# Fewer dense tiles and a limit of three gathers in flight in a two-layer graph network

### Which function is being tuned?

```python
# layer 0 (GINE-like)
h = relu(layernorm(x))
agg = segment_sum(h[src] + edge_attr, dst)
h = relu(agg @ W1 + b1) @ W2 + b2
x = x + batchnorm(h)
# layer 1 (two GCN convolutions, enorm = deg^-1/2[src] * deg^-1/2[dst])
h = relu(layernorm(x))
h = relu(segment_sum((h @ W1)[src] * enorm, dst) + b1)
h = relu(segment_sum((h @ W2)[src] * enorm, dst) + b2)
x = x + graphnorm(h)
```

### What was edited?

The dense tiles go from 60, 74 and 74 to 56, 68 and 68, so that more groups are gathered: a pass has 167 groups, and those from `QG = (128 * D * 17 - 1024) // 1280` on are gathered. That is 73, 53 and 53 groups in place of 66, 42 and 42, and 722, 522 and 522 gathers in place of 652, 412 and 412. Tiles built in all go from 76 to 70. The gathers signal one of three semaphores in turn, and a gather waits until the third one ahead of it has landed. The waits for steps stay, worked out anew by `step_paces` from the new order.

```diff
+AHEAD = 3
-DENSE = (60, 74, 74)
+DENSE = (56, 68, 68)
...
-        d_gat = [sem(f"d_gat{i}") for i in range(NSLOT)]
+        d_gat = [sem(f"d_gat{i}") for i in range(AHEAD)]
...
-        gat_sum, count = {}, [0] * NSLOT
+        gat_first, n_gat = {}, 0
...
             for i, n in enumerate(pl["gats"]):
-                slot = (pl["g0"] + i) % NSLOT
-                count[slot] += 16 * shape(pl["groups"][n])[1]
-                gat_sum[k, n] = count[slot]
+                gat_first[k, n] = n_gat
+                n_gat += shape(pl["groups"][n])[1]
...
-                        pe.wait_ge(d_gat[slot], gat_sum[k, v])
+                        for m in range(gat_first[k, v] + nt - 1, gat_first[k, v] + nt - 1 - min(nt, AHEAD), -1):
+                            pe.wait_ge(d_gat[m % AHEAD], 16 * (m // AHEAD + 1))
...
+                m = gat_first[k, pl["gats"][i]] + t
                 if pl["paces"][i][t] > 0:
                     pool.wait_ge(p_step, pl["n0"] + pl["paces"][i][t])
+                if m >= AHEAD:
+                    pool.wait_ge(d_gat[m % AHEAD], 16 * (m // AHEAD))
                 pool.indirect_dma_start(
                     out=gbuf(slot)[0:parts, t, :], out_offset=None, in_=tables[k],
-                    in_offset=bass.IndirectOffsetOnAxis(ap=idx, axis=0)).then_inc(d_gat[slot], 16)
+                    in_offset=bass.IndirectOffsetOnAxis(ap=idx, axis=0)).then_inc(d_gat[m % AHEAD], 16)
```

### What did one profiled run look like?

The page is one execution under the profiler, slowest core; times in us unless marked ns, Lnnn a source line. Parts: engine busy times, 40 slices in busy tenths (PEclk is TensorE's granted clock), DMA queues, the critical chain, the costliest instruction groups (busy, mean ns, idle before and its releaser), DMA issues.

```text
span 2896.0 us, 68963 instructions
## 1 busy us (share of the span) xinstructions
PE 2559.6 (88%) x27009; PEld 2354.6 (81%) x27009; DVE 1546.6 (53%) x3976; ACT 1409.2 (49%) x3517; POOL 1721.0 (59%) x1537
## 2 busy tenths in 40 slices
PE   1398899899888998994899999999998999999996
PEld 0286777777777777783799999999998999999996
DVE  9797888788888887885333433433421111111112
ACT  7486788788788787885634434434410000000001
POOL 5676677667767676751355555555516555655652
PEclk9998999999999999996899999999999999999998
DMA  3464555555555555553756556556566666566654
GB/s 113 108 174 136 153 158 163 137 162 165 167 137 162 161 146 155 162 155 124 215 191 210 167 194 213 168 193 212 170 233 202 206 203 199 202 208 201 203 200 148
DMA packets 328360, 505.15 MB, mean 174 GB/s; under 512 B 271167, under 2 KB 274560, under 8 KB 300896
## 3 DMA queue, kind: packets, MB, share of 16 engines
q1 hardware_dynamic: 264400, 295.04, 31.4%
q10 hardware_dynamic: 15120, 130.06, 11.8%
q0 software_dynamic: 48512, 75.52, 11.8%
HBM read 357.59 MB, written 142.90 MB: 173 GB/s over the span
## 4 chain that ended last, share of the span: by engine, by line
PE 70%; DVE 14%; ACT 5%; another core or an unknown queue 4%; issue 4%; DVEq 1%; DMA 1%; POOL 0%; SPq 0%; ACTq 0%; POOLq 0%
PE psum L1189 48%; PE psum L1165 7%; PE psum L1213 4%; DVE arena L1027 4%; PE psum L1206 3%; ACT arena L1308 2%; DVE arena L1037 2%; DVE arena L1053 2%; PE psum L1141 2%; ACT arena L1294 2%; PE psum L1284 1%; PE psum L1226 1%; PE psum L1230 1%; PE psum L1280 1%
## 5 line engine op out<-in xcount | busy, mean ns | idle before, releaser
L1391 POOL DMA_INDIRECT arena<-table,srcT x1470 | 1641.2, 1116 | 1019.2 <-PE psum L1189 701.2
L1189 PE MATMUL psum<-arena 128*128 128x193 bf16 (+1 forms) x20384 | 2061.4, 249 | 33.1 <-issue 19.6
L1189 PEld LDWEIGHTS psum<-arena 128*128 128x128 fp8e4 x20384 | 1785.2, 99 | 119.6 <-issue 46.6
L1308 ACT ACTIVATE arena<-psum 128x490 uint16<-128x490 f32 (+1 forms) x988 | 688.0, 697 | 549.0 <-PE psum L1165 470.3
L1027 DVE TENSOR_SCALAR arena<-iota,keyT,oddT 128x294 f16<-128x294 f16 x1976 | 639.3, 359 | 128.6 <-PE psum L1165 94.6
L1294 ACT ACTIVATE arena<-iota,modT 128x128 uint8<-128x128 f16 x1976 | 673.8, 393 | 9.1 <-issue 4.3
L1165 PE MATMUL psum<-arena 128*128 128x294 f16 x1976 | 573.0, 294 | 68.2 <-ACT arena L1294 33.7
L1371 ACT ACTIVATE cneg<-cst 128x1 f32<-128x1 f32 x25 | 5.1, 203 | 686.8 <-DVE arena L1114 686.8
L1165 PEld LDWEIGHTS psum<-arena 128*128 128x128 fp8e4 x1976 | 195.8, 99 | 135.2 <-issue 76.8
L1037 DVE SCALAR_TENSOR_TENSOR arena<-relT,iota 128x960 bf16<-128x960 f16 x248 | 283.1, 1142 | 0.0
L1053 DVE TENSOR_TENSOR arena<-arena 128x650 f32<-128x650 f32 x334 | 269.9, 808 | 7.6 <-issue 5.3
(11 more groups left out here) (235 smaller groups left out, 950.6 us busy)
## 6 DMA issues: line engine op xcount, KB each, us to landing
arena<-counts SPq DMA_DIRECT2D x132, 1568.0 KB, 8.0
counts<-arena ACTq DMA_DIRECT2D x76, 1568.0 KB
arena<-in_edge_attr_dram SPq DMA_DIRECT2D x166, 320.0 KB
arena<-table,srcT POOLq DMA_INDIRECT x1470
table<-arena SPq DMA_DIRECT2D x4, 1344.0 KB, 9.2
table<-arena ACTq DMA_DIRECT2D x24, 192.0 KB
table<-arena SPq DMA_DIRECT2D x4, 1008.0 KB, 8.4
arena<-in_x_dram SPq DMA_DIRECT2D x1, 3136.0 KB, 10.2
```

The lines of the kernel that those rows point to most:

```text
L1189: last = pe.matmul(ps_v[n % 2][0:PN, 0:xc], tile[0:PN, j, 0:PN], X[0:PN, j, 0:xc], start=(at == 0), stop=(at == J - 1))
L1308: act.activation(A2(slot)[0:PN, :, i // 2 * NWORD:i // 2 * NWORD + n_w], ps_b[at % NBANK][0:PN, 0:n_w * J].rearrange("p (x j) -> p j x", j=J),
L1391: pool.indirect_dma_start(out=gbuf(slot)[0:parts, t, :], out_offset=None, in_=tables[k], in_offset=bass.IndirectOffsetOnAxis(ap=idx, axis= ...
```

### How fast was the old version?

| | before |
|---|---|
| time, median of 3 | 2890.56 us (2887.88 to 2902.91) |
| the profiled execution: time / span | 2897.32 / 2896.0 us |
| busy: PE / PEld / DVE / ACT / POOL | 88 / 81 / 53 / 49 / 59% |
| dense matmuls L1189, in all | 20,384 (208 tiles) |
| matmuls of gathered groups L1213, in all | 1,476 |
| PE busy, 110 to 1330 us (pass 0) | 1074 of 1220 us |
| PE busy, 1520 to 2160 us (most of pass 1) | 635 of 640 us |
| PE busy, 2160 to 2840 us (most of pass 2) | 653 of 680 us |
| gathers of pass 1: first and last start | 1401.45 and 2116.84 us |
| gathers of pass 2: first and last start | 2171.45 and 2854.0 us |
| DMA share in pass 2 | 0.60 to 0.61 |

### What was expected?

TensorE was taken to bound all passes, GpSimd second. Savings of about 33 us each in passes 1 and 2 and 42 in pass 0, less row waits and 10 us for the new wait, gave about -75: 2815 us, range 2765 to 2890.

### Did it help?

Change in run time: +20.5%.

| | before | after |
|---|---|---|
| time, median | 2892.51 us (10 runs) | 3487.56 us (10 runs) |
| ratio after / before | | 1.2047, 95% interval 1.2015 to 1.2079 |
| profiled execution, span | 2896.0 us | 3496.6 us |
| TensorE busy / idle in the span | 2559.6 / 336 us | 2665.6 / 831 us |
| mean granted TensorE clock | 0.964 | 0.881 |

A forecast was written before the change was run, and what follows sets the result against it.

The forecast's parts named there:

- A dense tile taken out is time taken out, as long as the gathers keep up: All three passes: TensorE bounds them, so removing dense tiles saves their time; near -110 us with TensorE alone, 2780 us.
- -110 us: TensorE's sum: about 33 us less in each of passes 1 and 2, about 42 us less in pass 0.
- the 12 taken: Pass 0: each of four dense tiles removed with its build saves some 12 us, wait share included.
- GpSimd becomes the second limit: Gathers, all passes: 1.24 us each at best; pass 1 should just fit, pass 0 fits barely at 1134 of 1140 us.
- pass 2 gives back 20 to 30 us in waits for rows: Pass 2: 522 gathers need 668 to 700 us against 683 now, so TensorE waits 20 to 30 us for rows.
- 715 and some 700 were thought enough: Passes 1 and 2: 522 gathers at 1.28 us take 668 us, up to 700 when more meet S; pass 1 has 715.
- The wait for the third gather ahead: 10 us: GpSimd's new wait before each gather: binds only while a fetch of counts fills the DMA engines; 10 us allowed.
- the 3.7 us allowed for: At the densest, the wait for the third gather ahead comes 3.7 us after that gather's issue.
- The rival that was named: Passes 1 and 2: landings over 4 us under fetches set 1.45 us a gather, near 2940 us; slower by over 0.5%: 0.14.

### Why was the prediction wrong?

The main cause of the 20% is that GpSimd's gathers slow TensorE when many follow one another without a break, and both halves of the change make such runs. This is shown for passes 1 and 2, whose gathers take 215 and 248 us longer; pass 0, 172 us longer, is less clear. In the kernel before, with its tiles and gathers untouched, taking away only the pacing that breaks the runs made it 37% slower (ratio 1.367); with the fewer dense tiles, issuing only seven gathers of ten, and these spread evenly, took the time from 1.103 to 0.900 of the kernel before.

- *A dense tile taken out is time taken out, as long as the gathers keep up: -110 us for TensorE.* The step that failed is the one that took TensorE's time as independent of how densely GpSimd issues. The -110 us itself was, if anything, too little: with seven gathers of ten the smaller kernel is 294 us faster than the kernel before beside it (2642.94 against 2936.52 us), though that run also spares three gathers of ten. By the page of the kernel before, a tile's build is 7.5 us of matmuls (L1165, 573.0 us for 76 tiles), so that a tile of pass 0 with its build is 15.6 us and not the 12 taken, and the two builds that pass 1 is spared, which the sum left out, are 15 us. With all ten gathers, and no limit, the smaller kernel is 10.3% slower than the one before, although its matmuls on gathered rows stood idle only 41 us in all. TensorE hardly waited for the gathers; it was slowed while they ran.
- *GpSimd becomes the second limit, and pass 2 gives back 20 to 30 us in waits for rows.* A gather did take what was reckoned, 1.25 us from start to start at the densest, and that was the warning: gathers that need nearly the whole pass leave few breaks. Without the limit, pass 1's gathers took 838 us and pass 2's 829, where 715 and some 700 were thought enough. Number the gathers by their place in an unbroken run, which a gather continues if it starts within 0.36 us of the end of the one before it: the share of pass 2's gathers at the fourth or a later place went from 5% to 30% by the fewer tiles alone. At the sixth and seventh place TensorE stood idle 64% of the time there.
- *The wait for the third gather ahead: 10 us.* Mis-sized: alone it costs 8.2%, some 240 us. In part gathers land later than the 3.7 us allowed for: in the changed kernel, of 1,725 gathers with any landing signal on record, a tenth have the last recorded one over 6.2 us after their start, and 147 of 160 long waits with their signals on record end 0.7 to 0.8 us after the last landing signal of the third gather ahead. In part GpSimd makes up for each such wait with an unbroken run; with the limit alone 22% of pass 2's gathers are at the fourth place or later, and TensorE slows there as it does with the fewer tiles. With eight gathers allowed in flight in place of three the changed kernel took 3265.79 us, under 1% more than without any limit.
- *The rival that was named:* landings of over 4 us, 1.45 us a gather, 2940 us. It had the limit's mechanism and too small a size: the changed kernel takes 1.79 us a gather in passes 1 and 2, and it names the smaller half: the limit alone costs 8.2%, the fewer tiles alone 10.3%, and waits for rows are 143 us of some 600.
- *What else follows from it.* TensorE's granted clock fell from 0.964 to 0.881 on average, that is, part of the time was at the lower of its levels, 1.2 GHz. In the main part of pass 2 it was 1.00 before, 0.96 with fewer dense tiles alone, 0.87 in the changed kernel and 0.81 without pacing. In that part it never fell in the kernel before, and 34 times in the changed one, each time behind idle time of TensorE. That made the slow passes longer still: 747 of 6,272 dense matmuls there had the next one start 0.165 us behind them in place of 0.083, which is some 60 us.

What was ruled out: the signals of TensorE's steps (with a quarter of them 1.113 of the kernel before in place of 1.103 for the fewer tiles alone, and 1.204 for the whole change, as with all of them), the extra waiting instructions (they are there with eight in flight, too), and the fetches of counts as the main cause (with a seventh of each, run once, 1.147 in place of 1.205). What stays open is the path by which gathers slow TensorE. Its instructions start late, and the profile names no semaphore that they wait for. Two paths fail in the traces. Without pacing, TensorE stood idle 239.6 us between two dense matmuls in 1000 us of pass 2, and a block of instructions was on its way during 4.9 us of these. And while the changed kernel got through 11 dense matmuls in 6.40 us, the DMA engines moved rows of gathers alone, 0.25 MB in the 7 us from 2927 to 2934 us, so no fetch of counts was in the way.

Long runs are not all there is to it. In pass 0 of the kernel before 53% of the gathers already were at the fourth or a later place, yet TensorE stood idle only 17% of the time at the sixth and seventh and 27% from the eighth on, against 14% at the first two (59% at the sixth and seventh with the pacing taken away). TensorE there also waits on the building of tiles; pass 0 was not taken apart.

### What carries over to other kernels?

In this case an indirect gather cost TensorE as well as the engine that issued it: before work is moved from dense matmuls to gathers, look at how long the unbroken runs of gathers get, and how TensorE fares at the end of the longest ones in the trace of the kernel as it is. Where pacing is in place, its breaks are the resource; the limit on gathers in flight took breaks away here, since waits were made up for by runs. A stretch where two engines would both be at 95% by their own rows is not safe to price as the larger of the two, and a cheap test is to issue fewer gathers with all else the same.

### What did the runs show of the hardware?

- In passes 1 and 2, from about the fourth gather of an unbroken run on (one each 1.25 us), TensorE slowed down. In pass 2 of the kernel before without its pacing it was idle 12% at the fourth place, 56% at the fifth and 78% at the sixth and seventh; in pass 1 of the changed kernel 28, 57 and 57%. At the end of a run of ten it was down to about a sixth of its rate: 13 dense matmuls in 6.8 us from 3299.80 us on, without pacing, where 82 would fit at 8.09 us for 98. The stalls carry no releaser in the profile. In pass 0 of the kernel before it was much weaker (27% idle from the eighth gather on, against 84% in pass 2 without pacing).
- The Trainium skill, "SBUF — State Buffer", section "Who interferes with whom", states that only the port pair shared by VectorE and GpSimd contends in SBUF and that TensorE never waits on another engine. As to VectorE and GpSimd this trace agrees: the gather at 3004.67 us of the changed kernel, issued 0.12 us after VectorE began making S, took 1.84 us in place of 0.94. In the main part of pass 2 all 23 gathers of over 1.05 us ran beside a making of S, while 28 others that did so stayed under 1.05 us:

```profile
3004.55 1.15 DVE L1037 SCALAR_TENSOR_TENSOR arena<-relT,iota 128x960 bf16<-128x960 f16 x1
...
3004.67 1.84 POOL L1395 DMA_INDIRECT arena<-table,srcT  x1 [0.30 <-issue]
```

- What it says of TensorE differs from what was measured, if it is read as a statement on TensorE's time: gathers alone, made unbroken, cost 37%. The measurement decides; the path need not be SBUF's ports.
- The Trainium skill, "Runtime: NRT & Kernel Launch", section "Instruction fetch mechanics", states that engines stream their instructions by DMA in blocks of 16 KiB. The page of the changed kernel's profile agrees in the size (214 packets of the instruction queue, 3.51 MB, 16.4 KB each). In pass 2 there is one such packet to some 250 of TensorE's matmuls and weight loads, so the queue seems to be TensorE's. Around those 13 matmuls no block comes late: one started at 3295.15 us and took 1.02 us, and the next started at 3314.88 us, after the run of gathers and its stalls.
